# Language-model tower on one core: turnings of h put behind attention rows, A's turning beside the prefix sums of k

### What does this kernel compute?

```python
h = W[x] + einsum('dr,rbs->bsd', lora_B, lora_A[:, x]) * 2.0          # embedding + low rank
y = layernorm(h)
q = tanh(y @ W_Q) * (pi / 4); k = tanh(y @ W_K) * (pi / 4); V = y @ W_V   # q, k: one number a head
heads = cos(q) * cumsum(cos(k) * V) + sin(q) * cumsum(sin(k) * V)      # causal, along the tokens
heads /= cos(q) * cumsum(cos(k)) + sin(q) * cumsum(sin(k)) + 1e-6
h = h + einsum('deh,bthe->btd', W_O, heads)
h = h + layernorm(h) @ (W + up_aux @ lora_up @ lora_down @ down_aux).T + b
```

### Which lines change?

Every batch has four turnings of h: two of the next batch's h (for `qkv`) and two of the batch before's h after attention (for `ffn`). Three of them move from among the projections in `fill` to directly behind the attention rows 0, 1 and 2, ahead of that gap's first `weights`; in the last batch nothing moves, and in the first only the next batch's. The turning of A moves from between two thirds of `qkv` to directly ahead of the prefix sums of k. ScalarE's and VectorE's lists follow: `y_hi` now stands ahead of the gap's first `v_copy`, A's rounded copy behind `features`, and its `a_to_stack` behind `k_copies`.

```diff
--- before.py
+++ after.py
@@ -659,14 +659,8 @@
                         do_ffn(prev, c - 1)
                     return
                 if c < C - 1 and i > 0:
-                    if (c, i) == (0, 2):
-                        do_turn_y(0, nxt, 1)
-                    if (c, i) == (2, 2) and not first:
-                        do_turn_y(1, prev, 1)
                     qkv(nxt, 3 * c + i - 1)
                 if not first:
-                    if (c, i) == (1, 3):
-                        do_turn_y(1, prev, 0)
                     if (c, i) == (2, 3):
                         do_ffn(prev, 0)
                     if (c, i) == (3, 3):
@@ -686,11 +680,11 @@
                     qkv(b, N_THIRDS - 3)
                     misc_read.append((s_out, added(b + -2, 2)))
                     qkv(b, N_THIRDS - 2)
+                if not first:
+                    qkv(b, N_THIRDS - 1)
+                step(0)
                 if not last:
                     do_turn_a(nxt)
-                if not first:
-                    qkv(b, N_THIRDS - 1)
-                step(0)
                 k_sums(b)
                 turn_k(b)
                 if not first:
@@ -726,6 +720,10 @@
                         cross(b, c, half)
                     for g in range(G):
                         attend(b, c, g)
+                    if c == 0 and not last:
+                        do_turn_y(0, nxt, 1)
+                    if c in (1, 2) and not first and not last:
+                        do_turn_y(1, prev, c - 1)
                     for i in range(G):
                         if c < C - 1:
                             weights(b, c + 1, i)
@@ -873,12 +871,12 @@
                 if not first:
                     v_copy(b, N_THIRDS - 3)
                     v_copy(b, N_THIRDS - 2)
-                if not last:
-                    hi_of_turned(misc[:, 0:P], (s_atp, done(nxt, 1, 1)), s_ahi, None)
                 if not first:
                     v_copy(b, N_THIRDS - 1)
                 features(b)
                 left(0)
+                if not last:
+                    hi_of_turned(misc[:, 0:P], (s_atp, done(nxt, 1, 1)), s_ahi, None)
                 hi_of_turned(kt_ps, (s_ktp, done(b, 1, 1)), s_khi, (s_ast, done(nxt if not last else b, 1, 1)))
                 left(1)
                 hi_of_turned(qt_ps, (s_qtp, done(b, 1, 1)), s_qhi, (s_kmix, done(b, 1, 1)))
@@ -907,11 +905,11 @@
                             keep(b, first)
                         continue
                     if c < C - 1:
-                        v_copy(nxt, 3 * c)
                         if c == 0:
                             y_hi(0, y1_hi, nxt, 1)
-                        if c == 2 and not first:
-                            y_hi(1, y2_hi, prev, 1)
+                        elif not first:
+                            y_hi(1, y2_hi, prev, c - 1)
+                        v_copy(nxt, 3 * c)
                         v_copy(nxt, 3 * c + 1)
                         v_copy(nxt, 3 * c + 2)
                     if c == 1:
@@ -920,8 +918,6 @@
                             copy(wo_hi[:, :, :], raw_wo).then_inc(s_whi, 1)
                             act.wait_ge(s_ffc, 1)
                             copy(wff_hi[:, :, :], raw_ff).then_inc(s_whi, 1)
-                        else:
-                            y_hi(1, y2_hi, prev, 0)
                     if c == 2:
                         keep(b, first)
             iterations(act, run)
@@ -1156,8 +1152,9 @@
 
                 if not last:
                     a_copies(nxt)
+                k_copies(b)
+                if not last:
                     a_to_stack(nxt)
-                k_copies(b)
                 q_over_den(b)
                 k_to_mix(b, first)
                 if first:
```

More of the change, by code:

```diff
@@ L688, in run @@
                     qkv(b, N_THIRDS - 2)
-                if not last:
-                    do_turn_a(nxt)
                 if not first:
@@ L693, in run @@
                 step(0)
+                if not last:
+                    do_turn_a(nxt)
                 k_sums(b)
```

### What does the profiler show before the change?

How to read it: one execution, slowest core, us unless ns; L and a number is a source line. 1 busy time by engine, 2 the same in 40 slices (tenths; PEclk the granted TensorE clock), 3 DMA queues, 4 the chain that set the end, 5 groups by cost and what they waited for, 6 DMA issues and landing times.

```text
span 386.2 us, 8637 instructions
## 1 busy us (share of the span) xinstructions
PE 377.4 (98%) x3311; PEld 343.6 (89%) x3311; DVE 285.2 (74%) x579; ACT 194.0 (50%) x376; POOL 84.6 (22%) x134
## 2 busy tenths in 40 slices
PE   7999999999999999999999999999999999999996
PEld 5687888999989999899999999899998999989995
DVE  5878856888658784788748886587847887488674
ACT  3568466635436554445546354365544545463210
POOL 5601220007200180004500072001800013001223
PEclk9999999999999999999999999999999999999999
DMA  6700020002010021001110020100210000100011
GB/s 210 213 5 2 2 58 0 2 2 57 3 56 2 1 59 56 0 2 29 29 56 2 2 56 2 56 0 2 58 54 2 2 2 0 56 0 2 2 56 55
DMA packets 8274, 12.04 MB, mean 31 GB/s; under 512 B 1051, under 2 KB 6961, under 8 KB 8241
## 3 DMA queue, kind: packets, MB, share of 16 engines
q1 hardware_dynamic: 6288, 5.94, 4.7%
q0 software_dynamic: 1536, 4.33, 4.1%
q10 hardware_dynamic: 416, 1.28, 1.0%
HBM read 7.36 MB, written 4.19 MB: 30 GB/s over the span
## 4 chain that ended last, share of the span: by engine, by line
PE 87%; ACT 4%; POOL 2%; DVE 2%; issue 2%; DMA 1%; DVEq 0%; ACTq 0%; SPq 0%
PE ps L385 82%; PE ps L457 3%; PE ps L420 2%; ACT k_group L754 1%; POOL emb L347 1%; POOL emb L311 1%; DMA idx_sb<-in_idx 1%; DVE wts L1037 1%; ACT q_group L754 1%; ACT wo_hi L754 0%; ACT st_hi L754 0%; DVE st L938 0%; ACT y_hi L754 0%; PE ps L425 0%; DVE y_lo L974 0%
## 5 line engine op out<-in xcount | busy, mean ns | idle before, releaser
L1037 DVE TENSOR_TENSOR wts<-ps,cst 128x512 f32<-128x512 f32 x128 | 84.1, 682 | 3.7 <-PE ps L385 3.1
L385 PE MATMUL ps<-wo_hi,at_hi 128*128 128x256 f32 x256 | 73.6, 287 | 0.0
L385 PE MATMUL ps<-wo_lo,at_hi 128*128 128x256 f32 x256 | 72.1, 282 | 0.0
L385 PE MATMUL ps<-wo_hi,at_lo 128*128 128x256 f32 x256 | 71.8, 281 | 0.0
L337 POOL TENSOR_TENSOR ln_ve<-ln_mv,cst 128x2 f32<-128x2 f32 (+1 forms) x33 | 6.6, 199 | 283.5 <-DVE ln_mv L967 263.7
L385 PE MATMUL ps<-wqkv_hi,y_hi 128*128 128x352 f32 x192 | 64.3, 335 | 0.8 <-DVE y_lo L974 0.8
L385 PE MATMUL ps<-wts,V 128*64 128x128 f32 x1024 | 63.0, 276 | 0.0
L385 PE MATMUL ps<-wqkv_lo,y_hi 128*128 128x352 f32 x192 | 61.9, 322 | 0.0
L385 PE MATMUL ps<-wqkv_hi,y_lo 128*128 128x352 f32 x192 | 61.6, 321 | 0.0
L1061 DVE TENSOR_TENSOR at_lo<-ps,at_hi 128x512 fp32r<-128x512 f32 x64 | 43.9, 686 | 23.6 <-ACT at_hi L754 23.4
L763 ACT ACTIVATE V<-ps,ln_rstd 128x352 f32<-128x352 f32 x64 | 35.4, 555 | 48.8 <-PE ps L385 48.7
(11 more groups left out here) (96 smaller groups left out, 608.5 us busy)
## 6 DMA issues: line engine op xcount, KB each, us to landing
out_h<-outb SPq DMA_DIRECT2D x7, 512.0 KB, 2.8
wts<-in_wqkv ACTq DMA_DIRECT2D x1, 1056.0 KB, 5.9
outb<-in_wo SPq DMA_DIRECT2D x1, 1024.0 KB, 8.2
emb<-in_table,idx_cur POOLq DMA_INDIRECT x28, 2.9
raw_ff<-in_wff SPq DMA_DIRECT2D x1, 256.0 KB, 3.0
out_h<-outb SPq DMA_DIRECT2D x1, 256.0 KB, 2.1
out_h<-outb SPq DMA_DIRECT2D x2, 128.0 KB, 1.7
cst<-in_consts ACTq DMA_DIRECT2D x1, 198.5 KB, 2.7
```

What stands on the lines that cost most here:

```text
L385: return nc.tensor.matmul(*args, skip_group_check=True, **kw)
L1037: tt(wts[:, c % 2, g * HG:(g + 1) * HG, :], ps[:, 5 + n % 2, :].rearrange("p (h t) -> p h t", t=P), causal.unsqueeze(1).to_broadcast([P, H ...
```

### What were the times without the change?

| | |
|---|---|
| time, median of 3 runs | 387.84 us (387.75 to 388.46) |
| profiled execution, its own time | 388.04 us |
| its span | 386.2 us |
| TensorE matmuls busy (PE) | 377.4 us, 98% |
| TensorE weight loads busy (PEld) | 343.6 us, 89% |
| VectorE busy (DVE) | 285.2 us, 74% |
| ScalarE busy (ACT) | 194.0 us, 50% |
| turnings of h (128 transpositions) | 19.4 us, mean 273 ns |
| longest chain: TensorE's share | 87% |

### What was expected?

TensorE, busy 98% of the span, was taken as the bound: 387.84 - 1.7 (turnings of h) - 0.4 (A's turning) + 0.2 (waits) = 385.9 us; it predicted 386.0 us, range 384.8 to 387.5.

### Did it help?

Change in run time: -0.41%.

The time fell from 387.92 us to 386.05 us (medians of seven runs each), 1.87 us; the ratio is 0.9959 with a 95% interval of 0.9939 to 0.9979. The other six runs of the kernel after lie between 385.87 and 386.29 us; the profiled one took 388.63 us. Its first weights arrived late: TensorE stood 2.24 us for them, where it stood 0.85 in the kernel before, and from 8.3 to 12.5 us the granted clock was 0.59 of full speed, between its two levels of 1.2 and 2.4 GHz, where the kernel before had 1.00 at the same work. So this profile is read here mainly from the first turning of k on (25.34 us after its start), and its span is not compared.

The account below looks back on a forecast made before the run.

Parts of the forecast that it names:

- The mechanism: Gaps behind attention rows: a turning of h there shares the fp32 row's return to fp32r, leaving one return instead of two.
- The saving for each turning: Turnings of h moved behind attention rows: each saves one return of 0.09 us, 19 x 0.09 = 1.7 us.
- a saved return: A's turning beside the sums of k: saves the return less a little of entry, 7 x 0.06 = 0.4 us.
- a steady batch: Middle batches, where TensorE's matmuls follow without a gap: the same saving was counted for all 19 turnings of h.
- the tight place: Third row: first half's y_lo ends 0.42 us before the second half's turning would begin, and weights and masks ahead shift.
- 0.2 us for waits: Mainly the third row: allowance for TensorE waiting on y_lo, taken off the predicted saving.
- The slower outcome: Behind the rows: entry of 0.13 us eats 2.5, y_lo waits in six batches add 1.2; 389.4 us, slower chance 0.08.

### Why the total came out as predicted, and the steps did not

The prediction was 386.0 us and 386.05 us was measured, but its steps erred in both directions and cancelled: that the two figures are so close is luck. A stretch here is the time on TensorE from the start of one attention row, or of the turning of k, to the start of the next; the prediction counted the same saving for a moved turning in every batch.

**The mechanism was right for the turnings of h in the later batches.** The prediction said that going back from transpositions in fp32 to matmuls in fp32r costs something each time, that an attention row in fp32 pays this already, and that a turning put between the row and the next matmuls leaves one return where there were two. With the turnings of h put one weights matmul further on, away from the row, the stretches between the first rows went back from 6.75 to 6.81 us, as in the kernel before, and the kernel took 386.39 us. With them beside the row, and VectorE's list mended so that none of them waits for y, it took 385.35 us, 1.04 less, and 1.07 less between the first and the last turning of k.

**The saving for each turning was over-sized.** The prediction took 0.09 us, the excess of the projection matmul behind a turning (0.41 us instead of 0.32), and assumed that four transpositions cost 0.36 us anywhere. Behind the attention row they cost 0.41, and the pair of weights matmuls behind them 0.55 instead of 0.57: 0.09 + 0.02 - 0.05 = 0.06, and 0.06 to 0.07 us is what the stretches show. The 12 turnings behind the first two rows of the six batches after the first gave 0.79 us, not 1.1. The weight loads differ in the same sense, though no run shows that they are the cause. Kernel before, loads of the turning's operand between projections:

```profile
187.49 0.58 PEld L457 LDWEIGHTS ps<-cst,h 128*128 128x128 f32 x4
188.04 0.19 PEld L385 LDWEIGHTS ps<-wqkv_hi,y_hi 128*128 128x128 f32 x1
```

Kernel after, behind an attention row:

```profile
180.42 0.42 PEld L457 LDWEIGHTS ps<-cst,h 128*128 128x128 f32 x4 [0.17 <-issue]
180.81 0.30 PEld L385 LDWEIGHTS ps<-q_head,k_group 128*128 128x128 f32 x2
```

Between projections the first load began 0.22 us ahead of the first transposition (187.49 against 187.71), under the long matmul before it. Behind the row it began with the transposition, at 180.42, after 0.17 us without a load. The Trainium skill, "TensorE: Matmul & The Clock Gate", section "Step-by-step: what each phase is for", says that TensorE pulls the load of the next stationary operand ahead of matmuls still in flight, on conditions about row groups or a spare weight buffer. The loads between projections agree with that, with their 0.22 us; behind the row of 64-wide matmuls this trace shows no such lead.

**A's turning saved more than predicted, and in other places.** The prediction gave it a saved return, 0.06 us in each of seven places. In the later batches no such return shows: between projections the turning and the return behind it had cost 0.11 us together, and beside the prefix sums of k the turning alone costs 0.11. There the way into these sums became shorter instead, from 1.10 to 0.97 us between the last output projection and the turning of k, A's own 0.11 left out; why is not shown. The stretch that holds both places became 0.08 to 0.11 us shorter in five later batches, part of which came back as 0.07 us from the turning of k to the first row in two of them. In two of the seven places TensorE had stood until VectorE had copied A: 0.30 us at the end of the first batch, where the stretch became 0.39 us shorter, and 0.49 us ahead of the first turning of k, where a wait of 0.36 us for another operand took its place. With A's move alone the kernel took 386.94 us against 387.89.

**The first batch was not looked at.** The prediction multiplied a steady batch. In the first batch TensorE also waited 0.41 us, behind row 0, for a mask that VectorE made late; the moved turning fills most of that time, and the stretch fell from 7.48 to 7.04 us. With only the turnings behind rows 0 and 1 moved it fell the same way, to 7.06, while each later batch gained 0.06 to 0.07. Together with A's the first batch gave 0.86 of the 1.80 us that the traces show, where the prediction's own figures give it 0.09 + 0.06 = 0.15.

**The third row was named as the tight place, and its price was too low.** The prediction took off 0.2 us for waits and counted six savings there. Instead of saving anything, the gap lost 0.26 us in all: in three of six batches the turning waits, 0.32, 0.08 and 0.09 us, until the low part of the first half of y is made, and VectorE makes that behind the statistics of the second half. With those two swapped on VectorE the gap took 8.19 us in every batch (8.23 in the kernel before), instead of up to 8.51, which is 0.5 us in all; the kernel took 385.35 us, 0.70 less, and the stretches don't show where the rest of that lies. The slower outcome that the prediction named, 389.4 us, rested on an entry of 0.13 us behind the row and on this wait: the entry measured 0.05, and the wait came in half of the batches.

So the main cause of the 1.87 us is twofold, by the stretches, which account for 1.80: first-batch waits that the moves filled or stepped around (0.86 us, returns of that batch among them), and fp32 work put side by side in the later batches (0.79 us by the returns that the turnings behind rows 0 and 1 share, 0.49 by A's turning ahead of the sums of k, less 0.07 lost ahead of row 0), less 0.27 us at the third row. That the wait, not the transpositions behind the row, was the loss there, and that the neighbourhood, not the earliness, made the turnings of h save in the later batches, is shown by the swap and by the later placing. Not settled is what the return itself consists of: in the kernel before the first fp32r load behind a turning begins only at 188.04, 0.03 us ahead of its matmul, so an uncovered load and a price of changing the number format look alike here. Nor is it known why some batches take 0.07 us longer from the turning of k to row 0: one of the later batches in the kernel before, two in the kernel after, five with A's move alone.

### What carries over to other kernels?

On a TensorE that never stands still, price a small matmul by the distance between starts, with its neighbours: group those of one number format, and count what the entry costs as well as what the return saves. Multiplying a steady batch misses the first one, where a moved instruction can fill a wait; look for the waits there before summing. And when work is moved earlier, move its producers on the other engines with it: here the order of two groups of VectorE instructions was worth 0.5 us by the stretches, beside 1.8 for the whole change.

### What did the runs show of the hardware?

- A transposition of 128x128 in fp32 is recorded with 272 ns, but four take 0.36 us from the first start to the next instruction's between projections, and 0.41 behind 64-wide matmuls.
- An fp32r weights matmul with 512 columns takes 0.23 us to the next start behind fp32r matmuls, 0.34 behind the fp32 attention row and 0.32 behind fp32 transpositions.
